# Mixture of experts: turns and scatters of a quad moved among the next quad's experts, scatter in three bfloat16 terms

### What is the reference?

```python
capacity = max(1, int(Sz * CAP_FACTOR / E) + 1)
scores = jax.nn.softmax(jnp.einsum('bsd,ed->bse', x, router_w), axis=-1)
gate_vals, sel_idx = jax.lax.top_k(jnp.swapaxes(scores, 1, 2), capacity)
tokens = x[b_idx, sel_idx]
h = jnp.einsum('becd,edh->bech', tokens, w1) + b1[None, :, None, :]
h = jax.nn.gelu(h, approximate=False)
y = jnp.einsum('bech,ehd->becd', h, w2) + b2[None, :, None, :]
gated = y * gate_vals[..., None]
out = jnp.zeros_like(x).at[b_idx, sel_idx].add(gated)
```

### What does the change do?

The tail is taken apart. The turns of quad q-1 stand in experts 0, 1, 2 and 4 of quad q and its scatters in experts 2, 4, 5 and 6; after the last quad they run by themselves. The up products of the next quad's first expert stand beside the down products of expert 7. `sel` holds only ones and zeros, in bfloat16; the gate is multiplied in as the turned output leaves PSUM, and the gated value is split into three bfloat16 terms: the first on VectorE (on ScalarE for the last quad), the rest in float32 on VectorE, the second and third on GpSimd. The scatter makes three times as many products. `yT` is doubled and the normalisation's moments move to the end of a quad's loop on VectorE.

```diff
-        yT = sb("yT", [P, QB, NE, CAP])
-        ys = sb("ys", [CH, 2, NCH, D])
-        sel = sb("sel", [CH, QB, NCH, T])
+        yT = sb("yT", [P, 2, QB, NE, CAP])
+        YS = 3
+        ys = sb("ys", [CH, YS, 3, NCH, D], BF16)
+        rest = sb("rest", [CH, YS, NCH, D])
+        sel = sb("sel", [CH, QB, NCH, T], BF16)
...
+        GATHERS = {0: (0,), 1: (1,), 2: (2,), 3: (3,), 4: (4,), 5: (5, 6), 6: (7,), 7: ()}
+        TURNS = {0: 0, 1: 1, 2: 2, 4: 3}
+        OUTS = {2: 0, 4: 1, 5: 2, 6: 3}
+        BEHIND = {3: 0, 5: 1, 6: 2, 7: 3}
...
         @block.gpsimd
...
+            def rest_parts(q, b):
+                n = q * QB + b
+                pool.wait_ge(s["misc_free"], ring["t", q, b, 1] + 1)
+                nc.gpsimd.tensor_copy(ys[:, n % YS, 1], rest[:, n % YS]).then_inc(s["mid_part"], 1)
+                pool.wait_ge(s["mid_part"], n + 1)
+                nc.gpsimd.tensor_tensor(ys[:, n % YS, 2], rest[:, n % YS], ys[:, n % YS, 1], ALU.subtract).then_inc(s["last_part"], 1)
...
         @block.vector
...
+            def turned(q, b, part):
+                n = q * QB + b
+                c0, c1 = split[part]
+                dve.wait_ge(s["misc"], ring["t", q, b, part] + 1)
...
+                for c in range(c0, c1):
+                    if q < NQ - 1:
+                        nc.vector.tensor_scalar(ys[:, n % YS, 0, c, :], y(c), gate(c), None, ALU.mult).then_inc(s["first_part"], 1)
+                for c in range(c0, c1):
...
+                    m = nc.vector.scalar_tensor_tensor(out=rest[:, n % YS, c, :], in0=y(c), scalar=gate(c), in1=ys[:, n % YS, 0, c, :],
+                                                       op0=ALU.mult, op1=ALU.subtract)
+                m.then_inc(s["misc_free"], 1)
...
+            def quad(q):
+                u = q % 2
+                if q + 1 < NQ:
                     onehot(q + 1, 1 - u, 0)
                 for e in range(NE):
...
+                    if q + 1 < NQ and e % 2 == 0 and e // 2 + 1 < QB:
                         onehot(q + 1, 1 - u, e // 2 + 1)
+                    for unit in GATHERS[e] if q + 1 < NQ else ():
+                        take(q + 1, unit)
+                    if q > 0 and e in TURNS:
+                        turned(q - 1, TURNS[e], 0)
+                        turned(q - 1, TURNS[e], 1)
+                    if q > 0 and e in OUTS:
+                        out(q - 1, OUTS[e])
+                    if e in BEHIND and q < NQ:
+                        select(q, BEHIND[e])
+                    if e in BEHIND and q > 0:
+                        bn(q - 1, BEHIND[e])
+                    if q < NQ:
+                        y_out(q, e)
+                if q > 0:
+                    moments(q - 1)
...
         @block.tensor
...
+            def scatter(q, b):
...
+                for h in range(2):
+                    for part in range(3):
+                        for c in range(NCH):
+                            mm = nc.tensor.matmul(misc[:, bank("o", q, b), h * D:(h + 1) * D], lhsT=sel[:, b, c, h * P:(h + 1) * P],
+                                                  rhs=ys[:, n % YS, part, c, :], start=(part == 0 and c == 0),
+                                                  stop=(part == 2 and c == NCH - 1))
                 mm.then_inc(s["misc"], 1)
...
+            def quad(q):
+                u = q % 2
+                if q == 0:
+                    for j in range(NJH):
+                        up(q, u, 0, j, False)
                 for e in range(NE):
+                    for unit in GATHERS[e] if q + 1 < NQ else ():
+                        gather(q + 1, unit)
+                    if q > 0 and e in TURNS:
+                        turn(q - 1, TURNS[e], 0)
+                        turn(q - 1, TURNS[e], 1)
+                    if q > 0 and e in OUTS:
+                        scatter(q - 1, OUTS[e])
+                    for j in range(NJH if q < NQ else 0):
                         if e + 1 < NE:
                             up(q, u, e + 1, j, True)
+                        elif q + 1 < NQ:
+                            up(q + 1, 1 - u, 0, j, True)
+                        down(q, e, j, q > 0)
...
         @block.scalar
...
-                    if e == 1 and not last:
+                    if e == 3 and not last:
                         high_part(q + 2, u)
```

More of the change, by code:

```diff
@@ L2101, in stage_experts, with take_place, load @@
         block = ctx.enter_context(nc.Block())
[L2104 to L2107, removed]
         split = ((0, 3), (3, 5))
+        GATHERS = {0: (0,), 1: (1,), 2: (2,), 3: (3,), 4: (4,), 5: (5, 6), 6: (7,), 7: ()}
+        TURNS = {0: 0, 1: 1, 2: 2, 4: 3}
+        OUTS = {2: 0, 4: 1, 5: 2, 6: 3}
+        BEHIND = {3: 0, 5: 1, 6: 2, 7: 3}
+        ring = {}
+        def take_place(unit):
+            ring[unit] = len(ring)
+        for unit in range(8):
+            take_place(("g", 0, unit))
+        for q in range(NQ + 1):
+            for e in range(NE):
+                for unit in GATHERS[e] if q + 1 < NQ else ():
+                    take_place(("g", q + 1, unit))
+                if q > 0 and e in TURNS:
+                    take_place(("t", q - 1, TURNS[e], 0))
+                    take_place(("t", q - 1, TURNS[e], 1))
+                if q > 0 and e in OUTS:
+                    take_place(("o", q - 1, OUTS[e]))
+        bank = lambda *unit: ring[unit] % 4
         @block.sync
         def _(sp):
[L2112 to L2116, removed]
+            def load(q, slot):
+                if q >= 2:
+                    sp.wait_ge(s["misc"], ring["g", q - 2, 7] + 1)
                 nc.sync.dma_start(xs[:, slot, :, :], xn_d[bass.ds(q * 2 * QB, 2 * QB), :, :].rearrange("a p d -> p a d"))\
@@ L2122, in _ @@
             for q in range(4):
-                load(q, q % 2, q)
+                load(q, q % 2)
                 if q == 1:
@@ L2128, in _ @@
                 for u in range(2):
-                    load(i * 2 + u, u, 4)
+                    load(i * 2 + u, u)
             begin_loads(nc, arrive, loads)
@@ L2154, in low_part @@
                 nc.gpsimd.tensor_tensor(xl[:, slot], xs[:, slot], xh[:, slot], ALU.subtract).then_inc(s["low"], 1)
+            def rest_parts(q, b):
[4 more added lines that the diff above has]
+                nc.gpsimd.tensor_tensor(ys[:, n % YS, 2], rest[:, n % YS], ys[:, n % YS, 1], ALU.subtract).then_inc(s["last_part"], 1)
             low_part(0, 0)
             low_part(1, 1)
-            for q in range(NQ):
+            for q in range(NQ + 1):
+                if q > 0:
+                    rest_parts(q - 1, 0)
+                if q > 0:
+                    rest_parts(q - 1, 1)
                 if q + 2 < NQ:
                     low_part(q + 2, q % 2)
-                inverse(q)
+                if q > 0:
+                    rest_parts(q - 1, 2)
+                    rest_parts(q - 1, 3)
+                    inverse(q - 1)
             pool.wait_ge(s["shift_done"], NQ)
@@ L2173, in onehot, with take @@
                                             ALU.is_equal).then_inc(s["onehot"], 1)
-            def take(slot, unit, number):
+            def take(q, unit):
                 b, er = unit // 2, unit % 2
-                dve.wait_ge(s["misc"], number + 1)
+                dve.wait_ge(s["misc"], ring["g", q, unit] + 1)
                 n = NE // 2
-                nc.vector.tensor_copy(xg[:, slot, er * n:(er + 1) * n, b, :],
-                                      misc[:, unit % 4, 0:n * CAP]
+                nc.vector.tensor_copy(xg[:, q % 2, er * n:(er + 1) * n, b, :],
+                                      misc[:, bank("g", q, unit), 0:n * CAP]
                                       .rearrange("p (e c) -> p e c", e=n)).then_inc(s["misc_free"], 1)
@@ L2185, in y_out @@
                 dve.wait_ge(s["down_done"], q * NE + e + 1)
-                nc.vector.tensor_scalar(yT[:, :, e, :], yp[:, e % 2, 0:QW].rearrange("p (b c) -> p b c", b=QB),
+                if e == 0 and q >= 2:
+                    dve.wait_ge(s["misc"], ring["t", q - 2, QB - 1, 1] + 1)
+                nc.vector.tensor_scalar(yT[:, q % 2, :, e, :], yp[:, e % 2, 0:QW].rearrange("p (b c) -> p b c", b=QB),
                                         w["m_b2"][:, e:e + 1], None, ALU.add).then_inc(s["y_done"], 1)
[L2189 to L2202, removed]
-                    else:
-                        xb = k.X[:, bass.ds((q * QB + b) * 2, 2), :].rearrange("p a d -> p (a d)")
-                        nc.vector.tensor_tensor(xb, misc[:, bank, 0:2 * D], xb, ALU.add).then_inc(s["misc_free"], 1)
@@ L2207, in bn, with select @@
[L2207 to L2210, removed]
+            def select(q, b):
+                if q > 0:
+                    dve.wait_ge(s["misc"], ring["o", q - 1, b] + 1)
+                for c in range(NCH):
+                    nc.vector.tensor_scalar(sel[:, b, c, :], steps[0:CH, :], cols[:, 1, c, bass.ds(q * QB + b, 1)], None, ALU.is_equal)\
+                        .then_inc(s["sel_done"], 1)
@@ new lines, in turned @@
```

(120 more changed lines are left out.)

2 lines of the change are left out of this document (1 added, 1 removed).

### Where does the old version spend its time?

One profiled execution on the slowest core, in us unless ns is written; L12 is line 12 of the kernel. 1 busy time (PEld: TensorE's weight loads), 2 busy tenths in 40 slices (PEclk: granted clock), 3 DMA queues, 4 the chain that ended last, 5 costly groups with the idle time before them and its releaser, 6 DMA issues. The chain is left out here.

```text
span 3495.3 us, 49585 instructions
## 1 busy us (share of the span) xinstructions
PE 3058.7 (88%) x16500; PEld 2031.7 (58%) x16500; DVE 2353.5 (67%) x5412; ACT 1738.7 (50%) x3804; POOL 1241.1 (36%) x1238
## 2 busy tenths in 40 slices
PE   6999974999883799999649998889799999999989
PEld 2555554888741344444548887679645555555557
DVE  4888876555465677776655555213489999999964
ACT  2444321333352699999313333225366666666644
POOL 3444431000023477777310000422134444444432
PEclk9999976999997799999769999559999999999999
DMA  3000012111032101000221100000000000000001
GB/s 113 1 1 1 1 31 76 37 37 35 1 104 92 41 26 30 28 27 16 83 71 37 37 29 27 0 0 1 1 1 1 1 1 1 1 1 1 1 13 37
DMA packets 106556, 91.30 MB, mean 26 GB/s; under 512 B 15373, under 2 KB 96147, under 8 KB 104000
## 3 DMA queue, kind: packets, MB, share of 16 engines
q1 hardware_dynamic: 104928, 87.31, 7.9%
q10 hardware_dynamic: 1376, 0.82, 0.1%
HBM read 57.66 MB, written 30.15 MB: 25 GB/s over the span
## 5 line engine op out<-in xcount | busy, mean ns | idle before, releaser
L2370 ACT ACTIVATE m_x_hT<-m_x_hid,wm_b 128x260 f32<-128x260 f32 x512 | 242.8, 478 | 437.1 <-PE m_x_hid L2292 437.1
L1319 POOL TENSOR_TENSOR c_tE<-c_tE,c_tDm 128x256 f32<-128x256 f32 x512 | 373.4, 730 | 138.8 <-ACT c_tE L1279 125.4
L1202 DVE TENSOR_REDUCE c_tM<-c_tpa 128x2 f32<-128x512 f32 x512 | 330.2, 682 | 131.3 <-PE c_tpa L1104 130.4
L1279 ACT ACTIVATE c_tE<-c_tpb 128x512 f32<-128x512 f32 x512 | 310.0, 607 | 43.2 <-PE c_tpb L1121 43.2
L2292 PE MATMUL m_x_hid<-m_x_xg,wm_w 128*128 128x260 f32 x1024 | 306.7, 386 | 8.8 <-ACT m_x_hT L2370 5.3
L2300 PE MATMUL m_x_yp<-m_x_hT,wm_w 128*128 128x260 f32 x1024 | 301.1, 384 | 0.0
L1655 POOL TENSOR_TENSOR b_wkv<-b_at,b_rec 128x512 f32<-128x512 f32 x128 | 163.3, 1276 | 305.9 <-DVE b_rec L1591 305.9
L2148 POOL TENSOR_TENSOR rstd_all<-m_x_vareps,m_x_neg_half 128x8 f32<-128x8 f32 x16 | 26.4, 1649 | 654.0 <-DVE m_x_vareps L2231 654.0
L1104 PE MATMUL c_tpa<-c_tK,c_Qm 96*128 96x256 f16 x1024 | 205.3, 283 | 49.8 <-DMA c_Qm<-aug_d 36.6
L1121 PE MATMUL c_tpb<-c_Qm,c_tK 101*128 101x256 f16 x1024 | 198.8, 276 | 23.5 <-ACT c_tE L1279 23.4
L1260 ACT ACTIVATE c_tDm<-wc_pos,c_LD 128x128 f32<-128x128 f32 x512 | 209.0, 411 | 20.7 <-PEq L96 20.7
(11 more groups left out here) (345 smaller groups left out, 7388.2 us busy)
## 6 DMA issues: line engine op xcount, KB each, us to landing
m_x_ir<-idx_d SPq DMA_DIRECT2D x16, 1040.0 KB, 6.6
xn_d<-xn SPq DMA_DIRECT2D x32, 256.0 KB, 2.3
m_x_xs<-xn_d SPq DMA_DIRECT2D x16, 512.0 KB, 4.1
c_tK<-k_d SPq DMA_DIRECT2D x32, 192.0 KB
c_Qm<-q_d SPq DMA_DIRECT2D x128, 48.0 KB
wm_w<-in_m_w SPq DMA_DIRECT2D x2, 2048.0 KB, 10.4
gate_d<-c_pgate SPq DMA_DIRECT2D x16, 256.0 KB
q_d<-c_phi SPq DMA_DIRECT2D x32, 128.0 KB
```

Source lines behind the costliest of these rows:

```text
L1202: nc.vector.tensor_reduce(out=M[:, u % 2, 2 * h:2 * h + 2], in_=pa[:, h % 2], axis=AX.X, op=ALU.max).then_inc(s["max_done"], 1)
L1279: nc.scalar.activation(E[:, h % 8].rearrange("p a q -> p (a q)"), pb[:, h % 2, :], ACT.Exp).then_inc(s["exp_done"], 1)
L1319: nc.gpsimd.tensor_tensor(diag, diag, Dm[:, u % 2, h:h + 1, :].to_broadcast([P, 2, P]), ALU.mult).then_inc(s["dmul_done"], 1)
L2370: nc.scalar.activation(hT[:, e % 2, j, :], hid[:, c % 2, 0:QW], ACT.Gelu, bias=w["m_b1"][:, c:c + 1]).then_inc(s["gelu_done"], 1)
```

### How fast was the old version?

| what | value |
|---|---|
| median of three runs | 3493.65 us |
| profiled execution, its own time | 3497.12 us |
| span of the profiled execution | 3495.3 us, mean granted clock 0.92 |
| TensorE busy over the span | 3058.7 us (88%) |
| VectorE busy over the span | 2353.5 us (67%) |
| ScalarE, GpSimd busy over the span | 1738.7 us (50%), 1241.1 us (36%) |
| window 1880 to 2160 us, inside the second expert stage: TensorE, VectorE, ScalarE, GpSimd busy | 273.17, 148.81, 100.18, 20.37 us; granted clock 1.00 |
| one GpSimd subtraction of 128 x 1024 with a float16 result | 2142 ns |
| one VectorE copy out of PSUM, 104 x 384 / 104 x 256 | 550 / 415 ns |

### What did the forecast say?

The prediction took the tensor engine to set the time in the expert stages. Savings of 1.6 us per steady quad, with hand-over exceptions and a longer last tail, came to about 11 us per stage, 22 in all: 3472 us, range 3456 to 3493.

### Did it help?

Change in run time: -0.46%.

The kernel after takes 3484.64 us (median of 11 runs, 3477.23 to 3494.34) where the kernel before takes 3501.08 us (11 runs, 3492.93 to 3511.01). The ratio is 0.9954, 95% interval 0.9943 to 0.9966: faster by 0.46%, or about 16 us. The profiled execution has a span of 3475.9 us against 3495.3, which is 19.4 us less. (The forecast started from 3493.65 us, the median of the three runs of before known then; eleven runs put it at 3501.08. The two profiled executions, 3477.65 and 3497.12 us, are both faster than the medians.)

What follows compares the result with a forecast made beforehand.

Steps and rivals of the forecast that it cites:

- 120 bfloat16 products take 6.8 us instead of 8.96: Scatter of a steady quad on TensorE: one-pass products at an estimated 0.056 us each, weight loads hidden, 6.8 us for 8.96.
- The alternative of a 98 ns pace: Scatter: each bfloat16 product paced by its weight load, 11.8 us instead of 6.8, about 3550 us; slower kernel given 0.10.
- VectorE's added work, about 2.2 us per batch row, fits beside the experts: VectorE within the experts: ten short operations per batch, estimate 2.2 us, replace two copies and find slack.
- The gather must now wait at the quad's start: Start of a quad: TensorE stands still about 2.1 us for last output, moments and one-hot, formerly covered by four up products.
- The up products fit among the last expert's: Last expert of a quad: four up products that ran without down products beside them fit there, saving about 0.6 us.
- The steady quad goes from 44.4 to 42.8 us: Sum per steady quad: 31.6 + 2.25 (turns) + 6.8 + 2.1 = 42.8 us against 44.4, saving 1.6.
- The last quad's tail, alone and paced by GpSimd: End of a stage: tail alone on the chip, GpSimd about 2.7 us per batch, grows from 15 to about 18 us.
- The first quad has no turns or scatters: Quad 0 of a stage: it has no turns or scatters; no size of its own was given.

### Why the prediction held its range and where its steps were off

The kernel became 16 us faster (3501.08 to 3484.64 us). The forecast was 22 us less and 3472 us, in a range of 3456 to 3493 us, counted from 3493.65 us, the median of before known then; 7 of the 13 us between 3472 and 3484.64 come from that start alone.

The main cause of the measured outcome: TensorE bounds the expert stages, and the three bfloat16 terms take 2.0 us out of its scatter in each quad (the four batch rows that are worked on together). With the scatter back in float32 and all else as changed the kernel took 3505.91 us, a ratio of 1.0010 to before, so without this part nothing of the gain is left; the part is worth about 20 us. What the new order saves beside it (the waits of the old tail of turns and scatters, the up products that ran alone) is eaten by a new wait of TensorE at each quad's start, where the gather needs a one-hot that VectorE makes last: 2.15 us of idle time and in six of ten cases 1.67 us of half clock behind it. With the one-hot made earlier, so that this wait is gone, the kernel took 3455.20 us, about 33 us less than the change itself. And up to 9.5 us of the result come from a one-line move on ScalarE that the forecast left out, the making of the tokens' high half two experts later: with it undone the kernel took 3496.01 us (ratio 0.9981 against 0.9954). An estimate from these ratios: the new order without the terms and without this move would be some 13 us slower than before. That combination was not run.

Point by point:

- *120 bfloat16 products take 6.8 us instead of 8.96, with their weight loads hidden.* Right: 6.68 us, 55.7 ns each. The alternative of a 98 ns pace did not come. In all the terms save 2.01 us per quad (period 45.04 with the float32 scatter against 43.03 us), since the pair of records behind a bfloat16 scatter takes 0.06 us longer, four times per quad.
- *VectorE's added work, about 2.2 us per batch row, fits beside the experts.* It fits: VectorE was busy for 33 of 43 us in a quad, and with the wait gone TensorE was busy for 40.93 of 41.07 us. The work was under-sized: the ten operations of one batch row take 2.7 us on VectorE in the kernel after (1925.07 to 1927.74).
- *The gather must now wait at the quad's start for output, moments and one-hot, about 2.1 us.* The mechanism was right and the size was too small. The idle time is 2.15 us as forecast, but behind it the granted clock fell in six of ten hand-overs, from 2.4 to 1.2 GHz for a few products, and each time the quad was 1.67 us longer: 10 us in all. This is the step that failed: the wait was priced by its idle time alone. With the moments moved behind the one-hot the wait was 1.43 us, the clock never fell behind it, and the kernel took 3467.16 us: 17 us less than the change by the medians, of which 7 us are idle time removed.
- *The up products fit among the last expert's, which saves 0.6 us.* True of TensorE's busy time, and still a loss, since they were what covered the wait. With them put back at the quad's start the period fell from 43.03 to 41.62 us, and the kernel took 3456.83 us, about 30 us less. The forecast had both terms, 0.6 us saved and 2.1 us uncovered, and left out only the half clock.
- *The steady quad goes from 44.4 to 42.8 us.* Measured 43.03 us where the clock holds, and 44.70 us where it falls, which is more than before.
- *The last quad's tail, alone and paced by GpSimd at 2.7 us per batch row, grows from 15 to about 18 us.* The length came out, 15.45 to 17.93 us, but not for the reason given. GpSimd took about 2.1 us per row, and for the fourth it waited 1.15 us for VectorE. That the sum fits is luck.
- *The first quad has no turns or scatters,* and nothing else was said of it. A term was left at nothing: before the change ScalarE waited there 2.73 and 3.01 us for the load of quad 2, TensorE waited 2.52 and 2.80 us behind it, and in the second stage the clock was down afterwards. The forecast had the line that moves this operation by two experts before it and gave it no price.

So two unforeseen sizes of opposite sign, 10 us of half clock and up to 9.5 us from the early quad, nearly cancelled. That the range held is luck to this extent: with only the move on ScalarE undone the time was 3496.01 us, outside it. The rest of the miss is 0.2 us per quad and the scatter of the runs.

The Trainium skill, in "TensorE: Matmul & The Clock Gate", section "What's actually happening", says that the clock is set by how busy TensorE has been of late, with the slower level as the default that activity releases. This trace agrees: the records at 1.08 instead of 0.60 us stand behind the wait of 2.15 us. What decides between two hand-overs with the same wait, one with half clock and one without, no run here shows.

### What carries over to other kernels?

Before small products are paired away to save a few tenths of a microsecond, ask what they cover: work that stands between a late result and the next operation that needs it may be worth more as cover than its time. When a stretch is taken apart and spread, look at the order of work on the engine that feeds it. What the first operation of the next round needs should be made ahead of the last result of the round before. A wait on TensorE is to be priced with the clock behind it, and the first round of a loop is to be read by itself, for what has not yet been loaded shows only there.

### What did the runs show of the hardware?

- A bfloat16 product of 104 x 128 with 128 columns, each with its own weights, went every 55.7 ns, though the record of its weight load lasts 98 ns. The group in the kernel after, from 1889 to 1950 us (busy, mean of one, idle before):

```profile
L2356 PEld LDWEIGHTS m_x_misc<-m_x_ys,m_x_sel 104*128 104x128 bf16 x180 | 10.6, 98 | 0.1
```

  The Trainium skill, "TensorE: Matmul & The Clock Gate", section "Wait — 56ns, not 53.3ns?", states 55.6 ns from start to start at full clock for back-to-back products of 128 columns; this trace agrees.
- An idle time of 2.15 us on TensorE, between stretches of some 40 us without any, brought half clock in some hand-overs and not in others of the same run: in six of ten in the kernel after, three of ten with the float32 scatter, eight of ten with the high half put back. Waits of 1.43 us brought it in none of 18 (two in each of these runs, twelve in the run with the moments moved).
- Two one-hots on VectorE that take 0.87 us alone (at 1939.87 in the kernel after) took 3.59 us beside GpSimd's work, and TensorE shows no idle time there. The timelines of VectorE and GpSimd in the kernel after:

```profile
1928.60 1.40 POOL L2178 TENSOR_TENSOR m_x_ys<-m_x_rest,m_x_ys 104x640 bf16<-104x640 f32 x1
1929.19 3.59 DVE L2204 TENSOR_SCALAR m_x_oh<-m_x_ir,m_x_tok 128x520 f16<-128x520 f32 x2
1929.96 2.13 POOL L2172 TENSOR_TENSOR m_x_xl<-m_x_xs,m_x_xh 128x1024 f16<-128x1024 f32 x1
```

They end at 1932.78, just behind the GpSimd subtraction's 1932.09. The Trainium skill, "SBUF — State Buffer", section "Who interferes with whom", says that the two engines share a pair of ports, and that where VectorE works in one of its two-port modes, which operations of this kind can enter, the engine that issues first holds the pair for its whole instruction while the other is blocked. The rows fit that; no run here shows the mode.
